# Features stored feature by feature, and the diagonal product blocks picked out by the DMA

## The edit

`features` no longer holds a sample group's 4x27 columns together, padded to 32: it is stored by feature, then by place in the group (quad), tile and group, so that the 108 columns of a product operand lie 64 floats (256 bytes) apart, and both operands are the same 108 columns. The 108 x 108 output is evicted whole by one ScalarE copy. `products` has room for one tile; its diagonal blocks are taken by the DMA that writes `scratch`, with two DMAs for each of the four quads, for each tile apart. Pairs are read back for each tile apart in all steps. ScalarE waits for the writes of the tile before, and at a step's first tile for all pair loads of the step before, ahead of its first eviction. `weighted` shares `hid2`'s storage, and the padding's memsets are gone.

```diff
-        features = sb("features", [128, TILES, GROUPS, QUADS, SLOT_PAD], fp32)
+        features = sb("features", [128, FEATURES, QUADS, TILES, GROUPS], fp32)
-        products = sb("products", [128, FEATURES, COLS], fp32)
+        products = sb("products", [128, QUADS, FEATURES, GROUPS], fp32)
...
-        PAIR_LOADS = CHUNKS * READS_PER_CHUNK
+        PAIR_LOADS = TILES * CHUNKS * READS_PER_CHUNK
+        TILE_WRITES = 2 * QUADS
...
+        def write_scratch(queue, t, written):
+
+            for g in range(QUADS):
+                own = products[g:PROD_ROWS:QUADS, g, :, :]
+                queue.dma_start(scratch[t, g, 0:FEATURES, 0:FEATURES, :], own).then_inc(written, 16)
+                queue.dma_start(scratch[t, g, 0:FEATURES, FEATURES:WRAP, :], own[:, 0:SHIFTS, :]).then_inc(written, 16)
...
             def step(s, par, kind):
...
+                to_scratch(s, 0)
                 if kind in (SECOND, INNER):
                     finish_y(s, kind)
...
-                    to_scratch(s)
-                    for c in range(CHUNKS):
-                        read_scratch(sp, ALL_TILES, c, pairs_loaded)
+                    for t in range(TILES):
+                        if t > 0:
+                            to_scratch(s, t)
+                        for c in range(CHUNKS):
+                            read_scratch(sp, t, c, pairs_loaded)
...
             def copy_products(s, q, kind):
                 t, u = divmod(q, USES)
-                if q == 0 and first(s):
-                    act.wait_ge(padded, 1)
-                elif q == 0:
-                    act.wait_ge(scratch_written, s * 32)
+                if u == 0 and not (q == 0 and first(s)):
+                    act.wait_ge(scratch_written, (s * TILES + t) * (16 * TILE_WRITES))
+                    if t == 0:
+                        act.wait_ge(pairs_loaded, s * (16 * PAIR_LOADS))
                 act.wait_ge(prods_full, s * (TILES * USES) + q + 1)
...
-                for g in range(QUADS):
-                    quad = slice(SLOT_PAD * g, min(SLOT_PAD * (g + 1), PROD_ROWS))
-                    last = nc.scalar.copy(dst[quad, :, m0:m0 + GROUPS_PER_USE].rearrange("p j m -> p m j"),
-                                          prods[q % 2][quad, :, FEATURES * g:FEATURES * (g + 1)])
-                last.then_inc(prods_free, 1)
+                nc.scalar.copy(products[0:PROD_ROWS, :, :, m0:m0 + GROUPS_PER_USE],
+                               prods[q % 2][0:PROD_ROWS, :, 0:PROD_ROWS].rearrange("p m (j g) -> p g j m", g=QUADS)
+                               ).then_inc(prods_free, 1)
...
                 for j in range(GROUPS_PER_USE):
-                    group = features[:, t, GROUPS_PER_USE * u + j, :, :]
-                    last = nc.tensor.matmul(prods[q % 2][0:PROD_ROWS, j, 0:QUADS * FEATURES],
-                                            group.rearrange("d g f -> d (g f)")[:, 0:PROD_ROWS],
-                                            group[:, :, 0:FEATURES], start=True, stop=True)
+                    group = features[:, :, :, t, GROUPS_PER_USE * u + j].rearrange("d f g -> d (f g)")
+                    last = nc.tensor.matmul(prods[q % 2][0:PROD_ROWS, j, 0:PROD_ROWS], group, group,
+                                            start=True, stop=True)
```

More of the change, by code:

```diff
@@ L44 @@
 PASSES = [(0, 0), (1, 0), (0, 1)]
-SLOT_PAD = 32
 QUADS = 4
-PROD_ROWS = (QUADS - 1) * SLOT_PAD + FEATURES
+PROD_ROWS = FEATURES * QUADS
 GROUPS = 128 // QUADS
@@ L170, in build @@
         hid2 = sb("hid2", [128, NC2, STEP], fp32)
-        weighted = sb("weighted", [128, STEP], fp32)
+        weighted = hid2[:, 0, :]
         ones = sb("ones", [128, 1], fp32)
@@ L189, in build @@
         shared = [pb(f"shared{n}", [128, 512], fp32) for n in range(2)]
-        scratch = nc.dram_tensor("scratch", (128, WRAP, COLS), fp32, kind="Internal").ap()
+        scratch = nc.dram_tensor("scratch", (TILES, QUADS, FEATURES + 1, WRAP, GROUPS), fp32, kind="Internal").ap()
         gids_loaded = sem("gids_loaded")
@@ L209, in build @@
         consts_ready = sem("consts_ready")
-        padded = sem("padded")
         high_ready = sem("high_ready")
@@ L257, in shared_bank, with read_scratch @@
             return shared[place % 2 if first(s) else (par * (NP + len(MLP)) + len(MLP) + place) % 2]
[L259 to L269, removed]
+        def write_scratch(queue, t, written):
[3 more added lines that the diff above has]
+                queue.dma_start(scratch[t, g, 0:FEATURES, FEATURES:WRAP, :], own[:, 0:SHIFTS, :]).then_inc(written, 16)
+        def read_scratch(queue, t, c, loaded):
+            by_quad = scratch[t, :, :, :, :].rearrange("g i j m -> g (i j m)")
+            one_on = WRAP * GROUPS + GROUPS
             for part, shift, i0, n in PAIR_READS[c]:
-                start = tiles[0] * GROUPS * WRAP + i0 * one_on + shift * cols
-                src = by_quad[:, start:start + n * one_on].rearrange("g (i x) -> i g x", i=n)[:, :, 0:cols]
-                dst = of_tiles(x1[part:part + n, 1 + c, :], tiles).rearrange("q g t m -> q g (t m)")
+                start = i0 * one_on + shift * GROUPS
+                src = by_quad[:, start:start + n * one_on].rearrange("g (i x) -> i g x", i=n)[:, :, 0:GROUPS]
+                dst = x1[part:part + n, 1 + c, :].rearrange("d (g t m) -> d g t m", g=QUADS, t=TILES)[:, :, t, :]
                 queue.dma_start(dst, src).then_inc(loaded, 16)
@@ L340, in _ @@
                 if t == 0:
-                    pool.wait_ge(scratch_written, STEPS * 32)
+                    pool.wait_ge(scratch_written, ((STEPS - 1) * TILES + 1) * (16 * TILE_WRITES))
                 else:
-                    pool.wait_ge(last_scratch_written, 32)
-                read_scratch(pool, [t], BY_POOL, last_pairs_loaded[t][BY_POOL])
+                    pool.wait_ge(last_scratch_written, 16 * TILE_WRITES)
+                read_scratch(pool, t, BY_POOL, last_pairs_loaded[t][BY_POOL])
         @block.sync
@@ L383, in _, with to_scratch @@
                              ).then_inc(w1_loaded[(c + 1) % 2], 16)
[L385 to L390, removed]
+            def to_scratch(s, t):
+                sp.wait_ge(prods_free, s * (TILES * USES) + (t + 1) * USES)
+                write_scratch(sp, t, scratch_written)
+                sp.wait_ge(scratch_written, (s * TILES + t + 1) * (16 * TILE_WRITES))
             def step(s, par, kind):
@@ L404, in step @@
                 if kind != CLOSING:
-                    to_scratch(s)
-                    for c in range(CHUNKS):
-                        read_scratch(sp, ALL_TILES, c, pairs_loaded)
+                    for t in range(TILES):
[3 more added lines that the diff above has]
+                            read_scratch(sp, t, c, pairs_loaded)
                 else:
-                    to_scratch(s, [0])
                     for t in range(TILES):
                         if t == 1:
-                            sp.wait_ge(last_scratch_written, 32)
+                            sp.wait_ge(last_scratch_written, 16 * TILE_WRITES)
                         for c in range(CHUNKS):
                             if c != BY_POOL:
-                                read_scratch(sp, [t], c, last_pairs_loaded[t][c])
+                                read_scratch(sp, t, c, last_pairs_loaded[t][c])
                     finish_y(s, kind)
@@ L452, in copy_shared @@
                 if what == "pick":
-                    ins = nc.scalar.copy(features[:, :, :, :, NG + n].rearrange("d t m g -> d g t m"),
+                    ins = nc.scalar.copy(features[:, NG + n, :, :, :],
                                          src.rearrange("d (g t m) -> d g t m", g=QUADS, t=TILES))
@@ L469, in copy_turned @@
                 width = turn_width(q)
-                dst = features[:, t, :, :, TURN_WIDTH * n:TURN_WIDTH * n + width].rearrange("d m g f -> d g m f")
-                nc.scalar.copy(dst, turned[q % 2][:, 0:width, :].rearrange("d f (g m) -> d g m f", g=QUADS)
+                dst = features[:, TURN_WIDTH * n:TURN_WIDTH * n + width, :, t, :]
+                nc.scalar.copy(dst, turned[q % 2][:, 0:width, :].rearrange("d f (g m) -> d f g m", g=QUADS)
                                ).then_inc(turned_free, 1)
@@ L475, in copy_products @@
                 t, u = divmod(q, USES)
-                if q == 0 and first(s):
-                    act.wait_ge(padded, 1)
-                elif q == 0:
-                    act.wait_ge(scratch_written, s * 32)
+                if u == 0 and not (q == 0 and first(s)):
+                    act.wait_ge(scratch_written, (s * TILES + t) * (16 * TILE_WRITES))
+                    if t == 0:
+                        act.wait_ge(pairs_loaded, s * (16 * PAIR_LOADS))
                 act.wait_ge(prods_full, s * (TILES * USES) + q + 1)
[L482 to L485, removed]
-                for g in range(QUADS):
-                    quad = slice(SLOT_PAD * g, min(SLOT_PAD * (g + 1), PROD_ROWS))
```

(17 more changed lines are left out.)

## What the kernel has to compute

```python
e = stack([tbl_f[ids[:, f]] for f in range(27)], axis=1)      # 2048 x 27 x 128, fp32
interactions = einsum('bfd,bgd->bfg', e, e)                   # 27 x 27 per sample
x = lower_triangle(interactions)                              # 351 per sample
h = concatenate([bottom, x, bottom], axis=1)                  # 607
h = relu(h @ W_top1 + b_top1)                                 # 512
h = relu(h @ W_top2 + b_top2)                                 # 256
y = h @ W_top3                                                # 1
```

## The kernel as it stood

| | us |
|---|---|
| time, median of 3 runs | 431.26 |
| lowest, highest | 429.86, 432.48 |
| span of the profiled execution | 428.9 |
| TensorE matmul busy | 375.2 (87%) |
| TensorE weight load busy | 352.8 (82%) |
| ScalarE busy | 242.7 (57%) |
| VectorE busy | 203.8 (48%) |
| GpSimd busy | 302.5 (71%) |

### Its profile

One profiled execution on the slowest core, in us unless ns is written; L12 is line 12 of the kernel. 1 busy time (PEld: TensorE's weight loads), 2 busy tenths in 40 slices (PEclk: granted clock), 3 DMA queues, 4 the chain that ended last, 5 costly groups with the idle time before them and its releaser, 6 DMA issues.

```text
span 428.9 us, 7991 instructions
## 1 busy us (share of the span) xinstructions
PE 375.2 (87%) x2880; PEld 352.8 (82%) x2880; DVE 203.8 (48%) x619; ACT 242.7 (57%) x465; POOL 302.5 (71%) x329
## 2 busy tenths in 40 slices
PE   0516696998999999999999899999999899997897
PEld 0516696998989899998999899989999899986885
DVE  6266465194057901892069504890189206950030
ACT  1122456844856485846774486638583677446823
POOL 5787777777777777777777777777777777773220
PEclk9977798999999999999999999999999999998999
DMA  6645353264125421444125412542144412621320
GB/s 189 179 170 165 106 159 118 65 198 152 52 67 183 151 82 52 147 129 154 51 67 196 164 50 57 192 159 67 55 148 124 151 51 68 202 71 32 92 66 0
DMA packets 30634, 49.14 MB, mean 115 GB/s; under 512 B 19046, under 2 KB 21064, under 8 KB 29583
## 3 DMA queue, kind: packets, MB, share of 16 engines
q1 hardware_dynamic: 19311, 27.53, 18.3%
q0 software_dynamic: 10048, 20.07, 16.5%
q10 hardware_dynamic: 1248, 1.18, 0.9%
HBM read 38.26 MB, written 10.49 MB: 114 GB/s over the span
## 4 chain that ended last, share of the span: by engine, by line
POOL 66%; issue 23%; PE 5%; ACT 3%; DMA 1%; POOLq 1%; ACTq 0%; DVE 0%
POOL rows L313 66%; ACT products L488 2%; PE shared L681 2%; PE prods L650 1%; PE prods L732 1%; PE shared L650 1%; DMA rows<-in_tbl,gids 1%; DMA gids_all<-in_gather_ids 1%; POOL gids L324 0%; PE shared L704 0%; POOLq L322 0%; ACT hid L456 0%; PE turned L716 0%; DVE weighted L581 0%; ACT features L471 0%
## 5 line engine op out<-in xcount | busy, mean ns | idle before, releaser
L313 POOL DMA_INDIRECT rows<-in_tbl,gids x304 | 293.8, 966 | 92.3 <-issue 91.3
L596 DVE TENSOR_SCALAR onehot<-pids,row_id 125x256 fp32r<-125x256 int32 x512 | 159.8, 387 | 39.1 <-PE shared L640 33.4
L640 PE MATMUL shared<-onehot,halves 125*128 125x256 f32 x1024 | 146.2, 298 | 33.7 <-ACT features L453 15.8
L640 PEld LDWEIGHTS shared<-onehot,halves 125*128 125x128 f32 x1024 | 133.5, 201 | 41.5 <-issue 18.3
L488 ACT COPY products<-prods 32x216 f32<-32x216 f32 (+1 forms) x256 | 135.1, 528 | 36.6 <-PE prods L732 33.5
L732 PE MATMUL prods<-features 128*123 128x108 f32 x1024 | 124.7, 279 | 12.1 <-ACT products L488 5.7
L732 PEld LDWEIGHTS prods<-features 128*123 128x123 f32 x1024 | 118.0, 192 | 20.8 <-ACT products L488 9.4
L453 ACT COPY features<-shared 128x256 f32<-128x256 f32 x64 | 39.1, 612 | 74.9 <-PE shared L640 74.8
L577 DVE TENSOR_SCALAR weighted<-hid,w_sb 128x256 f32<-128x256 f32 x8 | 2.8, 354 | 127.6 <-ACT hid L458 127.6
L716 PE MATMUL turned<-ident,rows 128*128 128x128 f32 x304 | 47.7, 278 | 2.7 <-DMA rows<-in_tbl,gids 2.7
L650 PE MATMUL shared<-x_half,w_half 128*128 128x256 f32 (+1 forms) x336 | 46.3, 289 | 1.0 <-ACT hid L456 1.0
(11 more groups left out here) (25 smaller groups left out, 50.5 us busy)
## 6 DMA issues: line engine op xcount, KB each, us to landing
pids<-in_pick_ids SPq DMA_DIRECT2D x8, 1024.0 KB, 4.8
scratch<-products SPq DMA_DIRECT2D x7, 864.0 KB, 4.0
rows<-in_tbl,gids POOLq DMA_INDIRECT x304, 2.5
rows<-in_tbl SPq DMA_DIRECT2D x8, 500.0 KB
scratch<-products SPq DMA_DIRECT2D x7, 416.0 KB, 4.7
x<-scratch SPq DMA_DIRECT2D x84, 27.0 KB
x<-in_bottom_t SPq DMA_DIRECT2D x8, 128.0 KB
hid<-in_w_pairs SPq DMA_DIRECT2D x3, 234.0 KB
```

The source lines that it names most:

```text
L313: pool.indirect_dma_start(rows[:, par, t, g * DIM:(g + 1) * DIM], None, tables[f][:, :], bass.IndirectOffsetOnAxis(ap=gids[par][:, t * NG ...
L596: last = nc.vector.tensor_scalar(onehot[0:PICK_PART, (par * NP + n) % 2, c, :], pids[0:PICK_PART, n, :], row_id[0:PICK_PART, c:c + 1], Non ...
L640: last = nc.tensor.matmul(dst, halves[0:PICK_PART, n, half, c * DIM:(c + 1) * DIM], onehot[0:PICK_PART, (par * NP + n) % 2, c, :], start=( ...
```

## Expected

GpSimd's gathers were taken to set the pace until about 391 us, then the tail; with strided reads hidden, waits for product writes start layer 1 near 410.4 instead of 407.80, 2.6 us later, giving 433.9 us, range 429.5 to 478.

## Measured

Slower: a run takes 26.9% more time than it did.

| | before | after |
|---|---|---|
| median, us | 430.56 (4 runs) | 546.49 (4 runs) |
| lowest to highest, us | 428.55 to 432.48 | 545.67 to 547.08 |
| profiled execution: time; span, us | span 428.9 | 546.69; 544.7 |

The ratio after to before is 1.2694 (95% interval 1.2649 to 1.2739): 116 us slower.

A forecast was written before the change was run, and what follows sets the result against it.

The forecast's parts named there:

- What bounds the kernel: Until about 391 us GpSimd's 304 gathers set the pace; a step's savings are worth nothing unless the tail shortens.
- ScalarE's saving: Four eviction copies of 0.53 us become one, so some 1.2 us a use go, mostly off the path.
- The estimate of 0.9 us for one eviction: ScalarE's single product eviction, taken as four fifths of the elements of a 1.05 us table copy.
- I expect the stride to hide there: TensorE's product matmuls: at 117 ns for 108 columns it reads a float every second cycle or so, so strided reads cost nothing.
- The rival: Strided reads add 1.2 us to each of 64 uses, TensorE sets the pace, near 495 us; no separate chance given.
- The tail: After the last gather: writes hold ScalarE until 401.4 us, its own eight end at 409.9, layer 1 begins 2.6 us later.
- slower: Outcome for the whole kernel's time, given chance 0.63, against 0.25 for within 0.5% and 0.12 for faster by over 0.5%.

## Afterwards

### Why the prediction was wrong

The forecast was 433.9 us, at most 478; measured were 546.49 us. The main cause is the 256-byte step between the columns that TensorE reads for the product matmuls: the 1,024 of them kept it busy for 250.2 us in place of 124.7, and the granted clock was 1.00 in the middle steps of both kernels. With the columns put side by side again, and all else of the change kept but ScalarE's order of writing them (which became slower), the kernel took 442.71 us, so the step costs 103.8 of the 116 us. The rest, some 12 us, is the longer tail.

**What bounds the kernel: right as far as it went.** The forecast held that GpSimd's gathers set the pace until about 391 us, that ScalarE's saving was off the path, and that a much slower TensorE would become the pace. Where the columns were put side by side again, the evictions took 56.1 us in place of 135.1, and the last gather still began at 390.45 us, before at 390.15: the saving bought nothing. The estimate of 0.9 us for one eviction was measured at 0.88.

**The step that failed: "I expect the stride to hide there".** It was argued from 117 ns for 108 columns, 1.08 ns a column, that TensorE had time to spare between two reads. At a step of 256 bytes it had none. A product instruction took 98 ns with adjacent columns, 103 at 8 bytes, 203 at 16 bytes and 241 at 256 bytes, all for both operands at once. With only one operand strided by 256 bytes, either of them, and the other read from adjacent columns, it took 189 ns, 1.75 ns a column. What counts is mainly how many columns share 16 bytes, not how far apart they are. Both the load of the stationary operand and the read of the moving one pay: each alone adds 91 ns, and together they add 143, so their overlap hides 39 ns and no more.

**The rival was named, and too small.** The forecast priced a slow stride at 1.2 us for a use of 16 instructions, for about 495 us. Measured were 15.45 / 4 = 3.86 us against 1.87, 2.0 us more, in 64 uses 127 us; a step of TensorE's took 61.7 us, and the gathers, 38 a step at 1.25 us or 47.5 us, could hide only the 1 us by which they had been slower than TensorE's 46.55. With one operand strided a use took 3.02 us, 1.15 more, so 1.2 us a use was the right price for one strided operand, and the change strides two. That these kernels, at 497.71 and 497.27 us, also came near the forecast's 495 is in part luck: they have a tail some 10 us longer than the forecast's as well, and its sum for 495 isn't spelled out. No number in the trace of before argued against that rival; the range should have held it.

**The tail: right mechanism, mis-sized terms.** The forecast had ScalarE wait for the first tile's writes, then issue eight writes ahead of layer 1, for 2.6 us in all. With the columns put side by side again the kernel shows just this, and takes 12.8 us more than the kernel before (442.71 against 429.93 us). So "slower" would have come true by this path alone; the size would not. The first tile was evicted at 395.94 us, forecast 395.95. The terms that were off: an issue took 0.73 us and not 0.40 (ScalarE's first 1.31), both in SyncE's eight (5.8 us, forecast 3.2; landing took 1.5 us, forecast 2.2) and in ScalarE's (6.6 us, forecast 3.2); and behind the idle gaps of 6.13 and 5.34 us TensorE ran at the 1.2 GHz level (granted clock 0.53 and 0.50), so that the last 32 products took 5.86 us, and 24 layer-1 matmuls 5.34 us where the kernel before took 3.11 at a clock of 1.00. In order of time: ScalarE was held until 403.27 us and not 401.4 (1.9 us), its last eviction ended 7.7 us later and not 5.3 (2.4), its own eight writes and the way to layer 1 took 7.3 us and not 3.7 (3.6), and layer 1 took 2.2 us longer: 10.1 of the 10.2 us that the forecast of the tail lacked. How much two writes would save stays open: with two writes of the same bytes in place of eight ScalarE was free 2.0 us after its last eviction in place of 6.8, but the two landed only after 10.0 us, and the kernel took 444.57 us (the kernel before 430.12).

### What to carry to other kernels

In an fp32 matmul of about this size (108 columns on both sides), give both operands at least two columns in every 16 bytes: a layout that costs ScalarE or the DMA a strided access may still be the cheap one, if TensorE reads the result. When an engine off the path is relieved at the cost of an operand layout on the engine that is 87% busy, price the layout for each operand, and if no row shows a strided read, keep that case inside the range. Count the DMAs that stand on the path at the tail one by one, with an issue time each, and look at TensorE's granted clock behind each gap that the change opens: behind gaps of 5.3 and 6.1 us it was half of full speed here.

### What the runs showed of the hardware that was not expected

- Either operand strided by 256 bytes nearly doubles a product instruction, from 98 to 189 ns, and both together give 241 ns, less than the sum of the two losses (98 + 91 + 91 = 280).
- Grouping two floats is enough: at 8 bytes 103 ns, at 16 bytes 203 ns.
- Without the padding a use of 16 product instructions took 1.68 us with adjacent columns, where the kernel before, with 123 columns in the weight load and the moving columns in four runs of 27, took 1.87. Which of the two makes the difference is open.
- A shorter gap went with a low clock, too: in the kernel before, behind TensorE's wait of 2.46 us that ended at 388.89 us, the next use took 3.49 us in place of 1.87, at a granted clock of 0.52 from 390.50 to 392.88 us.
- ScalarE's writes into `features` pay for short runs of floats, so that the layout that suits TensorE best is the one that costs ScalarE most. The copies of transposed rows (in the kernel with adjacent columns, then at 8 bytes, then at 16 bytes) write single floats, pairs, and fours:

```profile
L463 ACT COPY features<-turned 128x512 f32<-128x512 f32 x64 | 74.6, 1165 | 19.8 <-PE turned L702 19.8
```

```profile
L463 ACT COPY features<-turned 128x512 f32<-128x512 f32 x64 | 50.3, 787 | 12.4 <-PE turned L702 12.4
```

```profile
L463 ACT COPY features<-turned 128x512 f32<-128x512 f32 x64 | 37.6, 588 | 2.8
```

1165, 787 and 588 ns for the same 512 elements; with 32 adjacent floats, as the change has it, it is 588 ns too.
- A DMA issue took 0.34 to 0.46 us with 128 partitions side by side and 0.68 to 0.74 us (1.31 for ScalarE's first) with every fourth partition of 108; with 108 adjacent ones about 0.60 us (1.20 for ScalarE's first). Which property of the transfer sets it was not tried.
